# Edge stage of a graph layer: one-hots in three slots chosen by step, a smaller step signal, and earlier W1/W2

## What was changed

There are three sets of one-hots, chosen by the step's place in the ring (0, 1, 0, 1, 2); the first unit of a step waits for the unit two before it, a further unit of the same step for the unit before it, as all did. The product that signals s_step has one row and one column of float16 in place of a float32 product with a 128x128 identity. W1 and W2 are loaded right behind the first five edge loads; ScalarE rounds them ahead of the last five steps, and VectorE takes their remainders after the first two of these. TensorE runs 24 float16 products of 512 columns, which nobody reads, between the turning of xn and the edges.

```diff
+    HOT_SLOT = (0, 1, 0, 1, 2)
+        hots = at("hots", O_RAW + 16 * KB, [3, J, P])
-        onehot = sb("onehot", [P, J, P])
...
                 load_edges(r, r)
+            for i, w in enumerate((W1, W2)):
+                sp.dma_start(raw[:, i, :].rearrange("p (k d) -> p k d", k=KD), w.rearrange("(k p) d -> p k d", p=P)
+                             ).then_inc(s_w12[i], 16)
             with sp.Fori(1, ROUNDS - 1) as i:
...
-            for i, w in enumerate((W1, W2)):
-                sp.dma_start(raw[:, i, :].rearrange("p (k d) -> p k d", k=KD), w.rearrange("(k p) d -> p k d", p=P)
-                             ).then_inc(s_w12[i], 16)
...
+            for i, w in enumerate((W1_h, W2_h)):
+                act.wait_ge(s_w12[i], 16)
+                act.copy(w[:, :, :], raw[:, i, :].rearrange("p (k d) -> p k d", k=KD)).then_inc(s_w12h, 1)
+
             for r in range(RING):
                 g = NSTEP - RING + r
                 if g + 1 < NSTEP:
                     to_psum((r + 1) % RING, g + 1, ROUNDS, J if g + 1 < NFULL else 1)
                 relu(r, g + 1, J if g < NFULL else 1)
-
-            for i, w in enumerate((W1_h, W2_h)):
-                act.wait_ge(s_w12[i], 16)
-                act.copy(w[:, :, :], raw[:, i, :].rearrange("p (k d) -> p k d", k=KD)).then_inc(s_w12h, 1)
...
-            dve.sem_inc(s_seg, J)
+            dve.sem_inc(s_seg, 2 * J)
...
-                dve.wait_ge(s_seg, u * J)
+                dve.wait_ge(s_seg, u * J + J)
...
-            def segment(g, width=J):
+            def segment(g, r, width=J):
...
+                dve.reg_mov(matmuls, dve.snap(unit, min_val=1, max_val=NSTEP * NT) * J)
                 with dve.Fori(lo, hi + 1) as k:
                     u = dve.snap(unit, min_val=1, max_val=NSTEP * NT)
+                    done = dve.snap(matmuls, min_val=J, max_val=(NSTEP * NT + 1) * J)
                     for j in range(width):
-                        dve.wait_ge(s_seg, u * J - (J - 1) + j)
-                        dve.tensor_tensor(onehot[:, j, :], node[:, bass.ds(k * P, P)],
+                        dve.wait_ge(s_seg, done - (J - 1) + j)
+                        dve.tensor_tensor(hots[:, HOT_SLOT[r], j, :], node[:, bass.ds(k * P, P)],
                                           dstT[:, bass.ds(g, 1), j].broadcast_to([P, P]), ALU.is_equal
                                           ).then_inc(s_hot, J // width)
                     accumulate(u)
                     dve.reg_mov(behind, k)
                     dve.reg_add(unit, unit, 1)
+                    dve.reg_mov(matmuls, u * J + 2 * J)
...
             for r in range(RING):
                 g = NSTEP - RING + r
-                if g == NFULL:
-                    split_low(0)
-                segment(g, J if g < NFULL else 1)
+                segment(g, r, J if g < NFULL else 1)
                 if r + 2 < RING:
                     add(r + 2, g + 2, ROUNDS, J if g + 2 < NFULL else 1)
+                if r < 2:
+                    split_low(r)
...
             hidden_low(0)
-            split_low(1)
...
+            def keep_warm(n, bank=6):
+
+                for _ in range(n):
+                    pe.matmul(ps[:, bank, :], ones[:, :], node[:, 0:BANK], start=True, stop=True)
...
             pe.wait_ge(s_xntc, NT)
-
+            keep_warm(24, 2)
...
-                        pe.matmul(acc, onehot[0:parts, j, :], ea[0:parts, r, j, :], start=(j == 0),
+                        pe.matmul(acc, hots[0:parts, HOT_SLOT[r], j, :], ea[0:parts, r, j, :], start=(j == 0),
                                   stop=(j == width - 1)).then_inc(s_seg, J // width)
                     pe.reg_add(unit, unit, 1)
 
-                pe.matmul(ps[:, 2, 0:1], ident[:, :], ident[:, 0:1], start=True, stop=True).then_inc(s_step, 1)
+                pe.matmul(ps[0:1, 2, 0:1], ones[:, 0:1], ones[:, 0:1], start=True, stop=True).then_inc(s_step, 1)
```

More of the change, by code:

```diff
@@ L689, in _ @@
             behind = dve.alloc_register("behind")
+            matmuls = dve.alloc_register("matmuls")
             dve.reg_mov(unit, 1)
@@ L721, in _ @@
                 for r in range(RING):
-                    segment(i * RING + r)
+                    segment(i * RING + r, r)
                     add((r + 2) % RING, i * RING + (r + 2), i + 1 + (r + 2) // RING)
@@ L1156, in _ @@
             second_layer(NC - 1)
-            def keep_warm(n, bank=6):
-                for _ in range(n):
-                    pe.matmul(ps[:, bank, :], ones[:, :], node[:, 0:BANK], start=True, stop=True)
             keep_warm(18)
```

## What the kernel has to compute

```python
N, E, D = 1250, 20000, 512                      # nodes, edges sorted by dst, width
xn  = layernorm(x)
msg = relu(xn[src] + edge_attr)                 # the edge stage: gather, add, relu
agg = segment_sum(msg, dst, N)                  # and sum per node
h   = xn + agg
h   = xn + relu(h @ W1 + b1) @ W2 + b2
h   = (h - mean(h)) * rsqrt(var(h) + eps) * gamma + beta
x   = x + h
x   = x + moe(layernorm(x))                     # 8 experts, top 2, H = 1024
```

## Baseline

| what | value |
|---|---|
| median of three runs | 826.0 us (818.2 to 826.55) |
| the profiled execution | 825.32 us, its span 823.5 us |
| PE busy | 735.0 us (89%) |
| VectorE, ScalarE, GpSimd busy | 473.0, 352.1, 240.6 us |
| PE, products with the one-hots (L1096) | 386 in 184.2 us, 34.4 us idle before them |
| GpSimd, gathers (L351) | 157 in 151.5 us |
| mean granted TensorE clock | 0.953 |

### One profiled run, no edit

One profiled execution on the slowest core, in us unless ns is written; L12 is line 12 of the kernel. 1 busy time (PEld: TensorE's weight loads), 2 busy tenths in 40 slices (PEclk: granted clock), 3 DMA queues, 4 the chain that ended last, 5 costly groups with the idle time before them and its releaser, 6 DMA issues.

```text
span 823.5 us, 12140 instructions
## 1 busy us (share of the span) xinstructions
PE 735.0 (89%) x3154; PEld 538.4 (65%) x3155; DVE 473.0 (57%) x792; ACT 352.1 (43%) x369; POOL 240.6 (29%) x224
## 2 busy tenths in 40 slices
PE   0486889899998999959999999999999999999992
PEld 0332434344446887846878888888888888888881
DVE  7475878888885448577374444734546346454420
ACT  2467676778664414412143423532335224342210
POOL 1577777777600000002213112121121131211110
PEclk9877999999999999758999999999999999999996
DMA  8989999999950120625464453625644347243015
GB/s 302 350 285 383 384 400 405 404 404 404 403 218 1 52 100 4 229 77 205 155 199 122 131 198 127 192 66 149 229 127 148 107 132 250 81 140 111 13 16 147
DMA packets 48539, 161.59 MB, mean 196 GB/s; under 512 B 5950, under 2 KB 5966, under 8 KB 43480
## 3 DMA queue, kind: packets, MB, share of 16 engines
q1 hardware_dynamic: 26048, 98.52, 32.0%
q0 software_dynamic: 18288, 54.87, 21.5%
q10 hardware_dynamic: 4184, 7.99, 2.7%
HBM read 146.99 MB, written 16.92 MB: 199 GB/s over the span
## 4 chain that ended last, share of the span: by engine, by line
PE 56%; POOL 14%; issue 11%; DMA 10%; DVE 5%; DVEq 1%; ACT 1%; POOLq 0%; ACTq 0%
PE ps L1048 14%; PE ps L1052 14%; PE ps L1050 14%; POOL xg L351 13%; PE ps L1096 6%; DMA rows<-x_rows,slot_i 5%; PE ps L1042 5%; DMA sum_rows<-y_sb,target 2%; DMA xg<-xn_rows,srcT 2%; PE ps L1191 1%; PE ps L1161 1%; DVE stats L617 1%; DMA x_sb<-in_x_dram 1%; DMA xn_rows<-xn 1%; DVEq L704 0%
## 5 line engine op out<-in xcount | busy, mean ns | idle before, releaser
L1096 PE MATMUL ps<-ea,onehot 128*128 128x512 f32 (+1 forms) x386 | 184.2, 626 | 34.4 <-DVE onehot L709 34.1
L351 POOL DMA_INDIRECT xg<-xn_rows,srcT x157 | 151.5, 965 | 69.0 <-issue 47.2
L1096 PEld LDWEIGHTS ps<-ea,onehot 128*128 128x128 f32 (+1 forms) x386 | 73.2, 198 | 115.2 <-issue 104.1
L379 POOL DMA_INDIRECT sum_rows<-y_sb,target x24 | 52.4, 2183 | 317.5 <-DVE y_sb L947 317.5
L685 DVE TENSOR_TENSOR ea<-ea,ps 128x1024 f32<-128x1024 f32 (+1 forms) x79 | 92.3, 1209 | 26.3 <-ACT ps L439 26.3
L1048 PE MATMUL ps<-gu_h,rT_h 128*128 128x512 f32 x384 | 105.9, 398 | 0.8 <-DVE rT_l L927 0.5
L439 ACT COPY ps<-xg 128x1024 f32<-128x1024 f32 (+1 forms) x79 | 77.5, 1006 | 62.2 <-DMA xg<-xn_rows,srcT 41.2
L1050 PE MATMUL ps<-gu_l,rT_h 128*128 128x512 f32 x384 | 102.8, 390 | 0.0
L1052 PE MATMUL ps<-gu_h,rT_l 128*128 128x512 f32 x384 | 102.8, 389 | 0.0
L934 DVE TENSOR_TENSOR hid<-hid,ps 128x512 f32<-128x512 f32 x48 | 30.8, 684 | 121.4 <-ACT hid L536 121.4
L536 ACT ACTIVATE hid<-ps 128x512 f32<-128x512 f32 x48 | 26.1, 596 | 168.5 <-PE ps L1052 168.5
(11 more groups left out here) (194 smaller groups left out, 860.3 us busy)
## 6 DMA issues: line engine op xcount, KB each, us to landing
ea<-in_edge_attr_dram SPq DMA_DIRECT2D x39, 1024.0 KB, 8.0
raw<-in_L_ffn_w_gate_dram SPq DMA_DIRECT2D x32, 512.0 KB, 3.9
raw<-in_L_ffn_w_up_dram SPq DMA_DIRECT2D x32, 512.0 KB, 4.9
raw<-in_L_ffn_w_down_dram SPq DMA_DIRECT2D x32, 512.0 KB, 4.8
x_rows<-xn ACTq DMA_DIRECT2D x2, 1280.0 KB, 7.0
sum_rows<-x_sb ACTq DMA_DIRECT2D x2, 1280.0 KB, 6.6
xg<-xn_rows,srcT POOLq DMA_INDIRECT x157, 8.5
out_dram<-sum_rows SPq DMA_DIRECT2D x1, 2496.0 KB, 9.2
```

The costliest lines, as they stand in the source:

```text
L351: pool.indirect_dma_start(xg[0:parts, g % RING, j, :], None, xn_dram[:, :], bass.IndirectOffsetOnAxis(ap=srcT[0:parts, g, j:j + 1], axis=0 ...
L379: pool.indirect_dma_start(sum_dram[:, :], bass.IndirectOffsetOnAxis(ap=target[:, n:n + 1], axis=0), y_sb[:, :], None, compute_op=ALU.add). ...
L1096: pe.matmul(acc, onehot[0:parts, j, :], ea[0:parts, r, j, :], start=(j == 0), stop=(j == width - 1)).then_inc(s_seg, J // width)
```

## Measured

Change in run time: +0.83%.

The changed kernel takes 830.55 us (median of 42 runs, 821.71 to 833.56) against 824.44 us (42 runs, 816.24 to 829.34) of the kernel before: a ratio of 1.0083, with a 95% interval of 1.0061 to 1.0105. It is slower by 0.6 to 1.05%, where 820.5 us was forecast.

What follows compares the result with a forecast made beforehand. The edge stage was taken to be bound by gathers until about 184 us, then by TensorE's own work until 254.95 us. Savings of 2 + 2 + 0.3 + 1, about 5 us, gave 820.5 us, range 813 to 827.

Steps and rivals of the forecast that it cites:

- the slack of ScalarE and VectorE: Last five steps of the edge stage: both engines get a few microseconds more work, which their slack mostly takes.
- TensorE's work alone that set the pace of the last 70 us: Edge stage from about 184 us to 254.95 us: TensorE works almost without a gap, so shortening its own work moves the end.
- the strongest way to the other side: Rounding and remainders (2.29 us each) delay relu and add in the last five steps, W1/W2 traffic delays early gathers: 829 us.
- The wait for one-hots: TensorE's 0.39 us wait in the edge stage goes where a step follows one of two units, about five times: 2 us.
- The signal: Edge steps: costs about 0.24 us of pipe time, the new one perhaps 0.1; over some 14 steps 2 us saved.
- Taking W1's remainder out of the last step: Last edge step: frees 2.29 us of VectorE, but TensorE is busy with the step before for most of it: 0.3 us.
- the hole of the DMA engines: Between 40 and 60 us, 272 GB/s: the 2 MB of W1 and W2 fill most of it, gathers gain hardly a microsecond.
- the dummies: TensorE ahead of the edges: they end well before the first unit and are given no gain.
- W2's earlier remainder: In the two layers TensorE is full, so taking this remainder earlier gains nothing there.

## Looking back

### Why the prediction was wrong

The change was forecast to save about 5 us and lost 6.1 us (830.55 against 824.44 us, ratio 1.0083, 1.0061 to 1.0105). In the traces 5.07 us are lost by the end of the edge stage, where TensorE turns agg (260.02 against 254.95 us). The main cause is that the remainders of W1 and W2, 2.29 us each on VectorE, were put ahead of the one-hots of the last steps, for which TensorE was already waiting. With the remainders alone put back, the kernel took 825.0 us beside 825.4 us of the kernel before, TensorE's wait near 240 us fell from 2.53 to 0.33 us and agg was turned at 255.71 instead of 260.02 us; with the W1/W2 part alone (early loads, rounding and remainders) put into the kernel before, the ratio was 1.0068 (1.0025 to 1.011).

- **The step that failed: that the slack of ScalarE and VectorE would mostly take the few microseconds more of work in the last five steps.** No row stood behind that slack, and VectorE had none there. Before the change its one-hots, the sum into agg and the adds of a later step (2.35 us) follow one another without a gap around a step of one unit: the one-hots begin at 237.67 and at 241.33 us, 3.66 us apart, as long as TensorE's own step of 3.67 us. So it was not TensorE's work alone that set the pace of the last 70 us. TensorE was already waiting 0.28 us at the first of these places; at the second no wait is shown, but the unit starts 0.50 us behind its one-hots, as at the first (0.49). A remainder went on the path nearly whole: the start of the unit at the first place slipped by 2.23 us. The remainders had been named as the strongest way to the other side, but by way of relu and add and at 829 us, above the range of 813 to 827. The Trainium skill (PSUM — Partial Sum Buffer, Engine vs sequencer instructions) says that VectorE's queue is strictly first in, first out; the trace agrees, the one-hots begin at 240.44 us, behind the remainder that starts at 238.24 us and takes 2.29.
- **What was not in the sum: the clock.** The gap of 2.53 us was followed by a unit of 5.24 us instead of 3.69, at the lower of the two levels, which cost another 1.55 us; most of the second remainder passed during that slow unit, and 0.54 us of wait were left of it. With the W1/W2 part alone the gap was 2.48 us and the clock stayed (3.69 us), and the second remainder cost 2.06 us in its place. The start of the unit after slipped by 4 us or more either way: 241.83 us before, 246.80 with the whole change, 246.14 with that part alone.
- **The wait for one-hots was to be gone after a step of two units: 2 us.** It is not gone: 0.43 us after, 0.39 before. The slot of the step before is not what held it: the one-hots stand behind the adds on VectorE. VectorE comes late to these adds in its turn, as it waits for TensorE before each one-hot of a step's second unit (1.92 us in all with the one-hots, the signal and the dummies alone), since the two units of a step still share a slot. Whether a slot for each unit would remove the wait, no run shows.
- **The signal was taken to cost 0.24 us, the new one 0.1: 2 us.** A step of one unit took 3.67 us before and 3.73 with the new signal. The 0.24 us were VectorE's, not the signal's: with either signal the unit behind starts 0.48 to 0.50 us after its one-hots begin, and what a signal costs TensorE is hidden by that. With the one-hots, the signal and the dummies alone, agg was turned 0.55 us earlier than before, and the time was the same (0.9974, 0.9926 to 1.0023).
- **Taking W1's remainder out of the last step was to give 0.3 us.** The short step starts 3.72 us after the unit before it, where it was 3.80.
- **W1 and W2 were to fill the hole of the DMA engines and leave the gathers a gain of hardly a microsecond.** They filled it (362 GB/s instead of 272 between 40 and 60 us), but there was a loss at first: ScalarE copied the gathered rows of the second step at 43.14 instead of 39.73 us, and the first unit started at 48.05 instead of 44.48 us. Of these 3.57 us 0.9 were there before the loads were issued (first gather at 26.09 instead of 25.18 us). The later DMA-bound part took most of it back, though not alike in every trace: with early loads and rounding but the remainders put back, agg was turned 1.31 us later (255.71 us) than with everything of W1 and W2 put back (254.40 us), while with the W1/W2 part alone the unit near 231 us started no later than before (230.55 against 230.63).
- **Right:** the dummies gave nothing that shows (the first unit took 6.10 us, 6.39 before), and W2's earlier remainder gained nothing in the two layers: they took 61.78 us with the W1/W2 part alone, 61.79 us with W2's remainder back among them, and 61.78 us before.

Left open: why TensorE also ran slowly at the start of the two layers. From the turn of agg to the end of the layers took 61.78 us before and 63.83 us after, at a clock of 0.66 instead of 1.00 between 260 and 270 us. The loss was 2.03 us as well with the remainders put back, 1.21 us with the one-hots, the signal and the dummies alone, and none with the W1/W2 part alone, but also none with only W2's remainder put back, which has the new signal and the dummies; each is one trace, and no run tells it apart. So it adds to the loss in some executions, and its part in the 6.1 us of the medians was not measured.

### What to carry to other kernels

Work that is moved to an engine with idle time is free only where that engine's queue is ahead of its consumer. Look for the consumer's wait at that very place, and where none is shown, look at how soon the consumer starts behind what it needs: here it was 0.50 us without a shown wait and 0.49 us with one, and a moved piece of work went on the path nearly whole at both. Before a buffer is doubled to remove a wait, look at what the waiting engine's producer did just before: if it was busy with other work in its queue, that buffer did not hold it at that moment, and the question is what made it late. And compare the stage's end, not its idle or busy total: here the idle total of the stage fell by 0.9 us, with dummies in 2.67 us of it, while its end came 5 us later.

### What the hardware showed unexpectedly

Gaps of 2.5 us in front of the same unit did not have the same effect on TensorE's clock: behind 2.53 us the unit took 5.24 and 5.39 us, at a granted clock that fell to 0.50 and 0.51 (two kernels), behind 2.48 us it took 3.69 us at 1.00 (a third, which has the old signal); each is one trace.

Where the clock falls also decides how long the router takes. In two of the six traces its products kept the higher level to the end (0.95 us for eight), and from the dummies behind the layers to the first product behind the router it took 35.57 us in both; in the other four they fell to the lower level on the way (1.71 us for eight), and it took 42.91 to 43.95 us. That is how a stage that was 7.12 us late came out level, and it is about the 8 us by which the times of one kernel differ from run to run. The Trainium skill (TensorE: Matmul & The Clock Gate, What's actually happening) says of the rise of the clock that its place varies from run to run of one kernel; what varies in these traces is the fall, which comes at 340 us in the profile of before (0.52 between 340 and 342 us) and behind 355 us in that of after (1.00 between 353 and 355 us).
